# Cross-attention and expert FFN on eight cores: x loaded as two half-height transfers, and filler products between the first projections

## The chip, the cores and the metric

The kernel runs on all 8 NeuronCores of one Trainium2 chip, each on its own rows, with no exchange between them. The metric is the device time in microseconds of the slowest core.

## The reference

Four sequences of 256 rows and 128 columns; 16 heads of 8; 32 experts of width 64 in 4 groups, of which 8 are taken, and one shared expert of width 128.

```python
x = x + xattn(layernorm(x), ctx, ctx, mask, w_q, w_k, w_v, w_o, b_o)
x = x + ffn(layernorm(x), gate_w, gate_bias, expert_*, shared_*)

def xattn(query, key, value, mask, ...):
    Q, K, V = split_heads(query @ w_q.T), split_heads(key @ w_k.T), split_heads(value @ w_v.T)
    scores = where(mask == 0, -1e9, Q K^T / sqrt(8))
    return softmax(scores) V @ w_o.T + b_o
# ffn: sigmoid gate, top 2 of 4 groups, top 8 experts, silu(x wg) * (x wu) -> wd, weighted, plus the shared expert
```

Everything is float32. All that bears on the change is the beginning: the layernorm of x, and the projections to K, Q and V.

## The kernel before

Core c takes 128 of the 256 query rows of sequence c // 2, all 256 rows of the context, and all experts. Nothing is looped over tiles of rows: each tensor has its 128 rows on the 128 partitions. The order on each engine is written out by hand, one block per engine, with semaphores between them.

**Loads.** SyncE (SP) issues nine transfers one after the other (L230 to L238): x (64 KB), q_in (identity, two columns of coefficients, the first two groups of Q weights), the mask, r_in (the rest of the K and Q weights), v_in (V, output and gate weights), the rows (biases), and three of 1088 KB with the FFN's weights. ScalarE issues one, k_in (the transposed context and the first two groups of K weights, 256 KB, L526), and then loads its table of functions.

**The layernorm of x.** VectorE waits for x (L623), does its statistics (L624, L625) and adds epsilon (L626); POOL takes the power of -1/2 (L252); VectorE writes xn (L628); TensorE transposes it against the identity (L370); VectorE copies it as xnT (L666).

**TensorE.** `keep_awake` (L351) issues products of constant ones, 32 columns by 512, whose result nobody reads: 8 of them, into the bank o_ps, at the very start (L364). Then it waits for k_in and does K projection 0 (L367); waits for q_in and xn and transposes xn (L370); K projection 1 (L371); waits for xnT and does Q projections 0 and 1 (L373, L374); waits for r_in and does K projection 2 (L376); waits for v_in and does V, two products (L380). Each float32 product appears as two instructions. Behind them stand the scores: for each head a mask product (bias times identity in bfloat16, L289) that writes the bank, and the product of stacked Q and K on top (L295). Then come K projection 3, Q projections 2 and 3 and the pipeline over 8 units of 2 heads: scores, exponentials (ScalarE), transposes of the probabilities (L317) and their products with V (L345).

**K and Q stacks.** For each group of four heads ScalarE copies the projection out rounded (`k_high_part`, L532; `q_high_part`, L537), VectorE builds the stack from it and the remainder (`k_split`, L635; `q_split`, L642). The first scores wait for two stacks of each.

**POOL.** After the power it makes the mask's bias (L255) and then, when x and the rows are there, xb = x + b_o (L258 to L260), which is used after the attention.

The FFN follows the attention: TensorE works through gate, up and down products, VectorE chooses the experts meanwhile, and the result is stored.

Of the kernel before, what the change touches and what calls it, by code (L numbers as in the profile page):

```python
# [21 lines left out]
P = 128  # L22
# [27 lines left out]
ROUTED_SCALING = 2.5  # L50
FILL = -3.0e38
TAKEN = 3.0e38
WARM = 8


CTX0, WK0, KPACK = 0, S, S + FIRST * P
# [14 lines left out]
def build(nc, x, kpack, qpack, rpack, vpack, rows, mask, wgT, wuT, wdT, out):  # L71
    with ExitStack() as ctx:
        def sb(name, shape, dt=F32):
            return ctx.enter_context(nc.sbuf_tensor(name, shape, dt))

        def psum(name, shape):
            return ctx.enter_context(nc.psum_tensor(name, shape, F32))

        def sem(name):
            return ctx.enter_context(nc.semaphore(name))  # L80


        x_sb = sb("x_sb", [P, D])
# [57 lines left out]
        o_ps = psum("o_ps", [P, 512])  # L141
        m_ps = psum("m_ps", [P, 512])

        d_x, d_k, d_q = sem("loaded_x"), sem("loaded_k"), sem("loaded_q")
# [34 lines left out]
        def k_weights(t):  # L179
            return k_in[:, WK0 + t * P:WK0 + (t + 1) * P] if t < FIRST else r_in[:, WK1 + (t - FIRST) * P:WK1 + (t - FIRST + 1) * P]  # L180
# [4 lines left out]
        def k_place(t):  # L185

            return (s_ps[:, 2, 0:S], s_ps[:, 3, 0:S], t_ps[:, 1, 0:S], o_ps[:, 0:S])[t]
# [39 lines left out]

        @block.sync
        def _(sp):
            sp.dma_start(x_sb[:, :], x).then_inc(d_x, 16)  # L230
            sp.dma_start(q_in[:, :], qpack).then_inc(d_q, 16)
            sp.dma_start(mask_sb[:, :], mask).then_inc(d_mask, 16)
            sp.dma_start(r_in[:, :], rpack).then_inc(d_rest, 16)
            sp.dma_start(v_in[:, :], vpack).then_inc(d_v, 16)
            sp.dma_start(row_sb[:, :], rows.partition_broadcast(P)).then_inc(d_rows, 16)
            sp.dma_start(wg_sb[:, :], wgT).then_inc(d_wg, 16)
            sp.dma_start(wu_sb[:, :], wuT).then_inc(d_wu, 16)
            sp.dma_start(wd_sb[:, :, :], wdT).then_inc(d_wd, 16)  # L238
            sp.wait_ge(y_ready, 1)
            sp.dma_start(out, y_sb[:, :]).then_inc(stored, 16)  # L240
            sp.wait_ge(stored, 16)

        @block.gpsimd
        def _(pool):
            nc.gpsimd.memset(minus_half[:, :], -0.5)
            nc.gpsimd.memset(v_wide[:, :, :, :, :], 0.0)
            nc.gpsimd.memset(gscore[:, NG:10], FILL)
            nc.gpsimd.memset(gtake[:, 2:8], FILL).then_inc(pool_set, 1)

            pool.wait_ge(pool_set, 1)  # L250
            pool.wait_ge(var_ready, 1)
            nc.gpsimd.tensor_tensor(rstd[:, :], vareps[:, :], minus_half[:, :], ALU.pow).then_inc(rstd_ready, 1)  # L252

            pool.wait_ge(d_mask, 16)
            nc.gpsimd.tensor_scalar(bias[:, :], mask_sb[:, :], 0.0, MASKED, ALU.is_equal,  # L255
                                    ALU.mult).then_inc(bias_ready, 1)

            pool.wait_ge(d_x, 16)  # L258
            pool.wait_ge(d_rows, 16)
            nc.gpsimd.tensor_tensor(xb[:, :], x_sb[:, :], bo_rows, ALU.add).then_inc(xb_ready, 1)  # L260

            pool.wait_ge(xb_mean_ready, 1)
            nc.gpsimd.tensor_scalar(xb_centred[:, :], xb[:, :], xb_mean_var[:, 0:1], None,
                                    ALU.subtract).then_inc(xb_centred_ready, 1)
            pool.wait_ge(wo_mean_ready, 1)
            nc.gpsimd.tensor_scalar(wo_centred[:, :], wo, wo_mean_var[:, 0:1], None,  # L266
                                    ALU.subtract).then_inc(wo_centred_ready, 1)

            pool.wait_ge(var_ready, 2)
            nc.gpsimd.tensor_scalar(vareps2[:, :], mean_var2[:, 1:2], EPS, None, ALU.add).then_inc(vareps2_ready, 1)  # L270
            pool.wait_ge(vareps2_ready, 1)
            nc.gpsimd.tensor_tensor(rstd2[:, :], vareps2[:, :], minus_half[:, :], ALU.pow).then_inc(rstd_ready, 1)

            pool.wait_ge(up_copied, 1)
            pool.wait_ge(gate_ready, EARLY[0] + 1)
            nc.gpsimd.tensor_tensor(gw_sb[:, EARLY[0], :], gate[:, EARLY[0], :], up_sb[:, :], ALU.mult).then_inc(pool_gu_ready, 1)

            pool.wait_ge(wb_ready, 1)
            for k in range(3, NFG):
                count = FFN_GROUPS[k][1]  # L280
                pool.wait_ge(gate_ready, k + 1)
                nc.gpsimd.tensor_tensor(gw_sb[:, k, 0:count * P].rearrange("f (i t) -> f i t", t=P),  # L282
                                        gate[:, k, 0:count * P].rearrange("f (i t) -> f i t", t=P),
                                        wb[:, :].unsqueeze(1).broadcast_to([P, count, P]), ALU.mult).then_inc(gw_ready, 1)

        @block.tensor
        def _(pe):
# [63 lines left out]
            def keep_awake(count, bank):  # L351

                for _ in range(count):
                    nc.tensor.matmul(bank[0:ROWS, :], ones[:, 0:ROWS], ones, start=True, stop=True, skip_group_check=True)  # L354

            def k_proj(t):
                return nc.tensor.matmul(k_place(t), k_weights(t), ctxT, start=True, stop=True)  # L357

            def q_proj(t):
                return nc.tensor.matmul(q_place(t), q_weights(t), xnT[:, :],  # L360
                                        start=True, stop=True)


            keep_awake(WARM, o_ps[:, :])  # L364

            pe.wait_ge(d_k, 16)
            k_proj(0).then_inc(k_ps, 1)  # L367
            pe.wait_ge(d_q, 16)
            pe.wait_ge(xn_ready, 1)
            nc.tensor.transpose(m_ps[:, 0:P], xn[:, :], ident).then_inc(xnT_ps, 1)  # L370
            k_proj(1).then_inc(k_ps, 1)  # L371
            pe.wait_ge(xnT_ready, 1)
            q_proj(0).then_inc(q_ps, 1)  # L373
            q_proj(1).then_inc(q_ps, 1)  # L374
# [148 lines left out]

        @block.scalar
        def _(act):
            act.dma_start(k_in[:, :], kpack).then_inc(d_k, 16)  # L526

            nc.scalar.activation(tiny[:, :], ones[:, 0:1], ACT.Exp)
# [75 lines left out]
            for k, (_, count) in enumerate(FFN_GROUPS):  # L604
                act.wait_ge(g_ready, k + 1)
                nc.scalar.activation(gate[:, k, 0:count * P], g_bank(k)[:, 0:count * P], ACT.Silu).then_inc(gate_ready, 1)  # L606
                if k == 3:

                    act.wait_ge(early_wb_ready, 1)
                    nc.scalar.activation(wb[:, :], m_ps[:, 0:P], ACT.Copy).then_inc(wb_ready, 1)  # L610

        @block.vector
        def _(dve):
            chain = [0]

            def link(ins):

                chain[0] += 1
                ins.then_inc(dve_step, 1)
                dve.wait_ge(dve_step, chain[0])  # L620


            dve.wait_ge(d_x, 16)  # L623
            link(nc.vector.bn_stats(stats[:, :], x_sb[:, :]))  # L624
            link(nc.vector.bn_aggr(mean_var[:, :], stats[:, :]))  # L625
            nc.vector.tensor_scalar(vareps[:, :], mean_var[:, 1:2], EPS, None, ALU.add).then_inc(var_ready, 1)  # L626
# [219 lines left out]
```

## Time and profile before

| | us |
|---|---|
| median of 3 executions | 54.68 |
| all three | 45.4, 54.78, 54.68 |
| the profiled execution, slowest core's span (core 6) | 43.7 |
| spans of all cores | 42.4 to 43.7 |

| core 6 | busy us | share of the span |
|---|---|---|
| TensorE, products | 37.3 | 85% |
| TensorE, weight loads | 27.3 | 62% |
| VectorE | 25.2 | 58% |
| ScalarE | 19.2 | 44% |
| POOL | 9.9 | 23% |

The span runs from the first to the last instruction of a core; the time has the start and end of the program in it too. The three times differ by more than 9 us among themselves, and the profiled execution is a fourth one. In the profile PE is TensorE's products, PEld its weight loads, DVE VectorE, ACT ScalarE, and a "q" behind a name is the engine's sequencer, which issues DMAs. Products are pipelined, so a product's duration holds some overlap with its neighbours; the chain of waits counts only what each adds.

### The profile page before, as it was taken

The numbers are of one execution on the slowest core, as the hardware profiler recorded it, in microseconds if no ns is written. First come the engines' busy times: TensorE is split into PE (matmuls) and PEld (weight loads), VectorE is DVE, ScalarE is ACT, GpSimd is POOL, SyncE is SP. The second block draws the span as 40 slices with busy tenths as digits, with TensorE's granted clock in tenths as the row PEclk, the third lists the DMA queues.
The fourth block names the chain that finished last, engine by engine and source line by source line (L and its number), as shares of the span: only waits on it lengthen the run. The fifth ranks groups of instructions, "written<-read, shape, count | busy, mean of one in ns | idle before, by whom it ended". The sixth has DMA issues, their size and how long they took to land.

```text
span 43.7 us, 759 instructions; the slowest of 8 cores (42.4 to 43.7 us)
## 1 busy us (share of the span) xinstructions
PE 37.3 (85%) x265; PEld 27.3 (62%) x265; DVE 25.2 (58%) x70; ACT 19.2 (44%) x61; POOL 9.9 (23%) x19
## 2 busy tenths in 40 slices
PE   3997418999999999999999997999999679779900
PEld 1421205985546775556677676989999479579700
DVE  0000546644786999559559224224899899995020
ACT  0940031545561998699922420268995007000000
POOL 5600095040000500000002300510046006993000
PEclk9999998556999999999999999999999999999999
DMA  0049798999999996000000000000000000000002
GB/s 0 2 169 382 114 169 233 396 350 335 342 334 342 366 342 215 16 0 15 0 0 0 7 0 0 0 0 0 7 0 15 0 0 0 0 0 0 0 0 60
DMA packets 1588, 4.61 MB, mean 105 GB/s; under 512 B 176, under 2 KB 944, under 8 KB 1200
## 3 DMA queue, kind: packets, MB, share of 16 engines
q1 hardware_dynamic: 1440, 4.29, 32.4%
q10 hardware_dynamic: 144, 0.26, 1.6%
q8 instruction: 2, 0.03, 0.3%
q14 instruction: 2, 0.02, 0.1%
HBM read 4.49 MB, written 0.07 MB: 104 GB/s over the span
## 4 chain that ended last, share of the span: by engine, by line
PE 59%; DVE 21%; DMA 9%; issue 4%; POOL 1%; ACT 0%; DVEq 0%; POOLq 0%
PE t_ps L317 10%; DMA x_sb<-in_x 9%; PE o_ps L345 9%; PE s_ps L295 8%; PE o_ps L503 7%; PE s_ps L289 5%; PE t_ps L486 5%; DVE hid L729 4%; DVE gmask L757 2%; PE m_ps L360 2%; PE o_ps L380 2%; PE t_ps L357 2%; PE t_ps L360 2%; PE o_ps L357 1%; POOL rstd L252 1%
## 5 line engine op out<-in xcount | busy, mean ns | idle before, releaser
L554 ACT ACTIVATE prob<-s_ps,minus_top 128x256 f32<-128x256 f32 x16 | 7.4, 484 | 0.5 <-DVE minus_top L649 0.5
L654 DVE TENSOR_REDUCE minus_top<-s_ps 128x2 f32<-128x512 f32 x7 | 4.8, 688 | 1.2 <-PE s_ps L295 1.2
L317 PE MATMUL t_ps<-q_in,prob 128*128 128x128 f32 x30 | 5.0, 287 | 0.0
L503 PE MATMUL o_ps<-wd_sb,hid 128*128 128x128 f32 x34 | 4.5, 281 | 0.5 <-DVE hid L729 0.5
L462 PE MATMUL s_ps<-x2T,wg_sb 128*128 128x128 f32 x34 | 4.5, 277 | 0.0
L503 PEld LDWEIGHTS o_ps<-wd_sb,hid 128*128 128x128 f32 x34 | 4.0, 191 | 0.8 <-DVE hid L729 0.7
L295 PE MATMUL s_ps<-k_stack,q_stack 24*128 24x256 f32 x16 | 4.3, 340 | 0.0
L662 DVE COPY probT<-t_ps 128x512 f32<-128x512 f32 x5 | 3.4, 687 | 1.4 <-PE t_ps L317 1.4
L345 PE MATMUL o_ps<-probT,v_wide 128*32 128x128 f32 x64 | 4.2, 278 | 0.0
L295 PEld LDWEIGHTS s_ps<-k_stack,q_stack 24*128 24x128 f32 x16 | 2.5, 188 | 2.7 <-issue 2.6
L462 PEld LDWEIGHTS s_ps<-x2T,wg_sb 128*128 128x128 f32 x34 | 4.1, 192 | 0.0
L354 PE MATMUL o_ps<-const-bfloat16-1.0 128*32 128x512 bf16 x8 | 3.4, 605 | 0.8 <-PEq L838 0.8
L317 PEld LDWEIGHTS t_ps<-q_in,prob 128*128 128x128 f32 x30 | 3.1, 141 | 1.4 <-issue 0.8
L282 POOL TENSOR_TENSOR gw_sb<-gate,wb 128x256 f32<-128x256 f32 (+1 forms) x3 | 3.3, 1120 | 2.9 <-ACT wb L610 2.9
L554 ACT ACTIVATION_READ_ACCUMULATOR prob<-s_ps,minus_top 128x1 f32 x16 | 3.4, 216 | 0.0
L289 PE MATMUL s_ps<-bias,identb 128*128 128x512 bf16 (+1 forms) x9 | 3.4, 374 | 0.0
L345 PEld LDWEIGHTS o_ps<-probT,v_wide 128*32 128x32 f32 x64 | 2.6, 109 | 1.0 <-issue 0.7
L624 DVE BATCH_NORM_STATS2 stats<-x_sb 128x6 f32<-128x128 f32 x1 | 0.3, 295 | 4.6 <-DMA x_sb<-in_x 4.6
L606 ACT ACTIVATE gate<-s_ps 128x512 f32<-128x512 f32 (+2 forms) x6 | 2.6, 472 | 0.3 <-PE s_ps L462 0.3
L532 ACT ACTIVATE k_high<-s_ps 128x256 fp32r<-128x256 f32 x2 | 0.8, 384 | 4.5 <-PE s_ps L357 4.5
L266 POOL TENSOR_SCALAR wo_centred<-v_in,wo_mean_var 128x128 f32<-128x128 f32 x1 | 0.6, 604 | 8.8 <-DVE wo_mean_var L682 8.8
L354 PEld LDWEIGHTS o_ps<-const-bfloat16-1.0 128*32 128x32 bf16 x8 | 1.0, 138 | 2.4 <-issue 2.4
(121 smaller groups left out, 60.2 us busy)
## 6 DMA issues: line engine op xcount, KB each, us to landing
wg_sb<-in_wgT SPq DMA_DIRECT2D x1, 1088.0 KB, 8.3
wu_sb<-in_wuT SPq DMA_DIRECT2D x1, 1088.0 KB, 11.0
wd_sb<-in_wdT SPq DMA_DIRECT2D x1, 1088.0 KB, 14.0
k_in<-in_kpack ACTq DMA_DIRECT2D x1, 256.0 KB, 4.2
r_in<-in_rpack SPq DMA_DIRECT2D x1, 256.0 KB, 5.9
q_in<-in_qpack SPq DMA_DIRECT2D x1, 193.0 KB, 3.9
v_in<-in_vpack SPq DMA_DIRECT2D x1, 144.0 KB, 5.8
mask_sb<-in_mask SPq DMA_DIRECT2D x1, 128.0 KB, 3.6
```

The source lines that it names most:

```text
L282: nc.gpsimd.tensor_tensor(gw_sb[:, k, 0:count * P].rearrange("f (i t) -> f i t", t=P), gate[:, k, 0:count * P].rearrange("f (i t) -> f i t ...
L289: nc.tensor.matmul(place, identb[:, :], bias[:, :].unsqueeze(1).broadcast_to([P, heads, S]), start=True, stop=False, skip_group_check=True)
L295: return nc.tensor.matmul(s_place(u, i), q_stack[rows_of, t, :], k_stack[rows_of, t, :], start=False, stop=True, skip_group_check=True)
L317: last = nc.tensor.transpose(t_place(u, i)[:, c, :], prob[:, u % P_RING, i, c * P:(c + 1) * P], ident)
L345: last = nc.tensor.matmul(o_ps[ROWS * r:ROWS * (r + 1), 0:P], v_wide[:, c, slot, r, :], probT[:, u % P_RING, c, i * P:(i + 1) * P], start= ...
L354: nc.tensor.matmul(bank[0:ROWS, :], ones[:, 0:ROWS], ones, start=True, stop=True, skip_group_check=True)
L462: last = nc.tensor.matmul(g_bank(k)[:, i * P:(i + 1) * P], wg_sb[:, (first + i) * P:(first + i + 1) * P], x2T[:, :], start=True, stop=True)
L503: last = nc.tensor.matmul(o_ps[:, 0:D], hid[:, k, i * P:(i + 1) * P], wd_sb[:, first + i, :], start=(k == 0), stop=(k == NFG - 1 and i == ...
L554: nc.scalar.activation(prob[:, u % P_RING, i, :], s_place(u, i), ACT.Exp, bias=minus_top[:, h:h + 1], accum_out=z[:, h:h + 1]).then_inc(p_ ...
L606: nc.scalar.activation(gate[:, k, 0:count * P], g_bank(k)[:, 0:count * P], ACT.Silu).then_inc(gate_ready, 1)
L654: nc.vector.tensor_reduce(minus_top[:, UH * u:UH * (u + 1)], s_bank(u).rearrange("q (i k) -> q i k", k=S), AX.X, ALU.max, negate=True).the ...
L662: nc.vector.tensor_copy(probT[:, u % P_RING, :, :].rearrange("k c q -> k (c q)"), t_bank(u)).then_inc(pT_dve, 1)
```

## The change

x is loaded as two transfers of 64 rows: the lower half first on SP's queue, where all of x stood, the upper half first on ScalarE's queue, ahead of k_in. Both add 16 to the one semaphore, and its two readers wait for 32. TensorE does 9 products of ones at the start instead of 8, three more between K projection 0 and the wait for xn, and one between K projection 1 and the wait for xnT. All of them write the bank o_ps, which V's products overwrite later.

```diff
-WARM = 8
+WARM, FILL_COUNT = 9, 3
@@ sync
-            sp.dma_start(x_sb[:, :], x).then_inc(d_x, 16)
+            sp.dma_start(x_sb[0:P // 2, :], x[0:P // 2, :]).then_inc(d_x, 16)
@@ gpsimd
-            pool.wait_ge(d_x, 16)
+            pool.wait_ge(d_x, 32)
@@ tensor
             pe.wait_ge(d_k, 16)
             k_proj(0).then_inc(k_ps, 1)
+            keep_awake(FILL_COUNT, o_ps[:, :])
             pe.wait_ge(d_q, 16)
             pe.wait_ge(xn_ready, 1)
             nc.tensor.transpose(m_ps[:, 0:P], xn[:, :], ident).then_inc(xnT_ps, 1)
             k_proj(1).then_inc(k_ps, 1)
+            keep_awake(1, o_ps[:, :])
             pe.wait_ge(xnT_ready, 1)
@@ scalar
+            act.dma_start(x_sb[P // 2:P, :], x[P // 2:P, :]).then_inc(d_x, 16)
             act.dma_start(k_in[:, :], kpack).then_inc(d_k, 16)
@@ vector
-            dve.wait_ge(d_x, 16)
+            dve.wait_ge(d_x, 32)
```

## Rows read from the trace of the kernel before

**Rows 1.** Cores: span and mean granted TensorE clock.
```profile
core 1: 42.4 us, clock 1.000
...
core 6: 43.7 us, clock 0.961
core 7: 43.4 us, clock 1.000
```

**Rows 2.** The page, core 6: 40 slices, busy and granted clock in tenths.
```profile
PE   3997418999999999999999997999999679779900
...
PEclk9999998556999999999999999999999999999999
```

**Rows 3.** Timeline of TensorE, core 7: start, us, instruction, idle time before and its releaser.
```profile
5.21 1.22 PE L357 MATMUL s_ps<-k_in 128*128 128x256 f32 x2 [0.88 <-DMA k_in<-in_kpack]
6.67 0.45 PE L370 MATMUL m_ps<-q_in,xn 128*128 128x128 f32 x1 [0.24 <-DVE xn L628]
...
10.03 0.27 PE L289 MATMUL s_ps<-bias,identb 128*128 128x256 bf16 x1
```

**Rows 4.** Timeline of TensorE, core 6.
```profile
0.76 3.39 PE L354 MATMUL o_ps<-const-bfloat16-1.0 128*32 128x512 bf16 x8 [0.76 <-PEq L838]
4.93 0.70 PE L357 MATMUL s_ps<-k_in 128*128 128x256 f32 x2 [0.78 <-DMA k_in<-in_kpack]
6.71 0.30 PE L370 MATMUL m_ps<-q_in,xn 128*128 128x128 f32 x1 [1.07 <-DVE xn L628]
...
10.11 0.42 PE L289 MATMUL s_ps<-bias,identb 128*128 128x256 bf16 x1
```

**Rows 5.** Timeline of TensorE, core 1.
```profile
5.66 0.45 PE L370 MATMUL m_ps<-q_in,xn 128*128 128x128 f32 x1 [0.18 <-DVE xn L628]
5.91 0.78 PE L357 MATMUL s_ps<-k_in 128*128 128x256 f32 x2
...
9.02 0.27 PE L289 MATMUL s_ps<-bias,identb 128*128 128x256 bf16 x1
```

**Rows 6.** Chain of waits, core 6, first 12 us: start, us, what.
```profile
0.73 3.84 DMA x_sb<-in_x
...
7.00 0.50 PE s_ps L357 x2
...
9.46 0.85 PE o_ps L380 x4
...
11.45 0.32 PE s_ps L289
```

**Rows 7.** Chain of waits, core 3, first 12 us.
```profile
2.08 6.03 DMA r_in<-in_rpack
...
8.86 0.44 PE o_ps L380 x4
```

**Rows 8.** Timeline of TensorE, core 0.
```profile
5.98 0.45 PE L370 MATMUL m_ps<-q_in,xn 128*128 128x128 f32 x1 [0.50 <-DVE xn L628]
...
8.17 1.22 PE L357 MATMUL t_ps<-k_in,r_in 128*128 128x256 f32 x2
```

**Rows 9.** Chain of waits, core 7, first 12 us.
```profile
7.97 0.43 PE t_ps L360 x2
...
8.83 0.85 PE t_ps L357 x2
9.68 0.52 PE o_ps L380 x4
```

**Rows 10.** Timeline of TensorE, core 3.
```profile
6.57 0.39 PE L360 MATMUL m_ps<-xnT,q_in 128*128 128x128 f32 x2
...
8.16 0.70 PE L357 MATMUL t_ps<-k_in,r_in 128*128 128x256 f32 x2 [1.21 <-DMA r_in<-in_rpack]
```

**Rows 11.** Timeline of all engines, core 6: the issue of k_in.
```profile
0.72 0.39 ACTq L526 DMA_DIRECT2D k_in<-in_kpack  x1
```

**Rows 12.** The page's DMA issues, core 6: size and us to landing.
```profile
k_in<-in_kpack ACTq DMA_DIRECT2D x1, 256.0 KB, 4.2
...
out<-y_sb SPq DMA_DIRECT2D x1, 64.0 KB, 1.5
```

## Prediction, made before the changed kernel was run

> **What bounds the kernel now.** I read the spans first [rows 1]: the slowest core, 6, takes 43.7 us, the quickest 42.4, and all run one program, so the time is that of the core with the worst luck. The page's slices say that TensorE is busy in nine tenths of most of them, and that the granted clock dips once, in slices 7 to 10 [rows 2]. So TensorE is the bound, and the start decides when its dense part begins. To see how far that holds, set the start of the first mask product (L289) beside the span: 10.03 on core 7 (span 43.4), 10.11 on core 6 (43.7), 9.02 on core 1 (42.4) [rows 1, 3, 4, 5]. What follows takes 33.4, 33.6 and 33.4 us. So what the change can move is the time up to the first mask product, apart from the clock later on.
>
> Then the chain of waits over the start. On core 6 it starts with x (issued at 0.73, landed at 4.57), goes through statistics, POOL's power and xn to the transpose (L370) at 6.71, and from there through TensorE alone [rows 4, 6]. On core 3 it comes from r_in, which lands at 8.11, and just K projection 2 and V stand behind it [rows 7]. So there are two kinds of cores: on one x and a low clock set the start, on the other r_in does, and an earlier x is worth nothing there.
>
> The clock wants its own reading, because the spans' view gives 1.000 for core 7 [rows 1] where durations double: the pair of products of K projection 0 takes 1.22 us there and 0.70 on core 6 [rows 3, 4]. The first is the 1.2 GHz level, the second 2.4. I go by durations. Core 1, idle for only 0.18 us before its transpose, has 0.78 for the next pair: its clock rose in it [rows 5]. Core 0, idle for 0.50, still has 1.22 for the pair at 8.17 [rows 8]. Core 7, idle for 0.88 before K projection 0 and 0.24 before the transpose, has 0.85 in the chain for the pair at 8.83, and only then a quick V, 0.52 against core 6's 0.85 [rows 3, 6, 9]. Core 6 was high at 4.93, idled 0.78 and 1.07 us, and then comes the dip [rows 2, 4]. Core 3 idled 1.21 us for r_in and kept its clock: the pair behind took 0.70 [rows 10].
>
> **The change part by part.** x in halves: the upper half goes first on ScalarE's queue, so k_in is issued one issue later, 0.39 us [rows 11] and a gap of 0.04, together 0.43. x's halves no longer share the DMA engines with k_in's first 0.43 us. No row has half of x alone. Its landing is bounded by 3.84 us from issue, as now, and by the 1.5 of a transfer of the same 64 KB alone, though a store [rows 6, 12]: nothing gained to 2.3 us gained. (A loss would need the second queue's half to land after a whole x on the first; both are issued at 0.72.) I take 0.3, near the first, the nearer row. ScalarE's table load also moves by 0.43, and lies beside k_in's landing with over 2 us to spare. SP's queue has the same number of issues, so q_in, r_in and v_in stay where they are. POOL's add for xb waits for the rows, which are issued last of these, and the mask's bias stands ahead of it in POOL's queue, not behind.
>
> The Trainium skill, DMA: Bandwidth & Descriptors, section Rules for kernel authors, says that two transfers to disjoint partition halves share the same engines and bring nothing. By it x lands as now, and only k_in's delay is left. The sum below comes out the same by either, because x is no longer what the transpose waits for.
>
> k_in later: from 0 (if the engines and not the issue set its landing) to 0.9 (if q_in, now issued at the same moment, takes half of them while k_in moves: some 0.43 again). k_in takes 4.2 us to land and x 3.84 [rows 6, 12]: most of it is not transfer, so I take the issue's delay, 0.43. That is late next: k_in heads TensorE's queue, and the transpose, K projection 1 and both Q projections stand behind it, and behind those ScalarE's high parts and VectorE's stacks.
>
> The fills: three behind K projection 0, one behind K projection 1, and a ninth warm-up ahead. One costs 0.42 at the low clock (3.39 / 8 [rows 4]). At the high clock it is between 0.21 (half, an estimate) and 0.32 (the mask product of the same 512 columns [rows 6]); I take 0.21. The ninth warm-up ends at 4.4 to 4.6 and lies beside k_in's flight; where k_in has landed it costs 0.1 to 0.3.
>
> Core 6, the slowest: k_in 4.93 + 0.43 = 5.36; K projection 0, 0.50 [rows 6]; three fills, 0.63: the transpose can go at 6.5, with xn ready at 6.71 - 0.3 = 6.4. So TensorE, not x, starts it, 0.2 earlier than now. Transpose 0.30, K projection 1 0.50, fill 0.21: Q at 7.5, as now (7.00 + 0.50). If the clock came down here as now, nothing would be gained. But TensorE's idle time falls from 0.78 + 1.07 = 1.85 to 5.36 - 4.4 = 1.0, less than the 1.21 that core 3 bore, so I expect no dip. Then Q twice, each between 0.21 (half of 0.43 [rows 9]) and 0.39 [rows 10], taken as 0.33; K projection 2 0.50; V 0.44 [rows 7]: 7.5 + 1.6 = 9.1, with r_in in at 8.1, against V's end at 9.46 + 0.85 = 10.3 now. Core 6 gains 1.2 and goes to 42.5.
>
> Core 7, where k_in comes last (5.21 [rows 3]): K projection 0 at 5.64, 0.85 at the low clock, three fills 1.27: transpose at 7.8 against 6.67. Its own 0.45, K projection 1 0.85 and a fill 0.42: Q at 9.5 instead of 7.97 [rows 9]. By about then its clock has risen in the trace of now (0.52 for V at 9.68). The rest at the high level is 1.6: 11.1, against 10.2 now. Core 7 loses 0.9 and goes to 44.3. It pays because it still idles 5.64 - 4.6 = 1.0 with a low clock, more than the 0.50 after which core 0 was still low. Had its clock risen by 6.4, as on core 1, half-price fills would give Q at 8.0 and V's end at 9.6: 0.6 gained.
>
> Cores where k_in landed before the eight warm-ups ended (0, 1 and 3 among them): idle time ahead of the transpose is filled altogether. The fills end after xn, so some 0.4 is lost at the transpose where the clock is low, but it should be up by about 6.4, as on core 1. r_in then binds K projection 2, and behind it V ends 0.7 sooner than at the low level (0.50 + 0.44 against 1.22 and 0.4 more). They gain 0.3 to 0.6 where the clock was low, nothing on cores 1 and 3.
>
> **The sum** for the slowest core: 44.3 if one like core 7 occurs, 43.0 if none does, as the others come down. k_in lands late on two of the cores shown, so I expect one mostly, not always at full price, and take 43.9. Around the span lie 1.7 us: 45.4, the lowest of the three times, less 43.7. That gives 45.6. The other two times, 54.68 (the median) and 54.78, lie 9.3 us higher, and no core of the profiled execution shows anything of that length. The forecast is against 45.4, like with like: no change that can be told. (About 2% is what a measurement of this kernel can tell from no change.)
>
> **The rivals.** Slower: a core with a late k_in has its clock low right up to the scores. The place is K projection 0 to V. The price on core 7: Q at 9.5, then 0.43 + 0.43 + 0.85 + 0.85 [rows 6, 9] = 12.1 against 10.2, span 45.3, time 47.0. It decides once the clock of a core with k_in after about 5.2 rises later than 10.5. For it: two late landings now. Against it: with the fills TensorE never idles from 5.6 on, and all cores shown had risen by 9.7.
>
> Faster, the first: all cores are at the full clock by 6.4, or k_in is hardly later. The slowest takes 42.6 to 42.9, the time is 44.3 to 44.6. For it: cores 1 and 3 [rows 5, 10]. Against it: core 7's k_in.
>
> Faster, the second: the executions at 54.7 are the same trouble carried on. Dense TensorE work of some 9 us at the full clock costs 9.3 more at half of it. A core that waits for r_in while its clock is low could go on low; with the fills it has no such wait. Then the median falls from 54.7 to 45.6. For it: cores 0 and 7 are low until past 8.8 [rows 8, 9]. Against it: they did rise, and nothing was low after 11.
>
> The change does nothing: x is not on the path of a core like 3, and the fills lie in idle time. Time 45.4.
>
> **How the numbers follow.** The forecast, with the do-nothing case, executions at 54.7 staying as often as they were: 0.50, within 2%. Slower: 0.22. Faster, first 0.08 and second 0.20: 0.28. The level is a question of its own: 0.6 for a median near 45 (the forecast's own range is 44.3 to 47.0) and 0.4 for one still near 54.7, so a range that leaves out no more than 2 in 10 reaches from 44.3 to 55.0.
>
> **What would show it.** Right: k_in landing 0.4 later; the transpose started behind the fills and no longer by xn; no dip of the granted clock between 7 and 11 us on a core that was high early; the first mask product at 9.1 to 9.5 on most cores, near 11 on one with a late k_in; the span less that start still 33.4. Wrong: k_in landing where it did, a core low after 11 us, or a transpose still waiting for xn.

## The result and the profile after

| | before | changed |
|---|---|---|
| executions | 45.01, 45.40, 54.68, 54.78 | 48.55, 48.81, 49.00, 49.00 |
| median | 50.04 | 48.91 |
| profiled execution, slowest span | 43.7 | 46.8 |

The ratio of the executions in which no core loses some 9 us (two before, four of the changed kernel) is 1.080, with a 95% interval of 1.068 to 1.093: in such executions the change makes the kernel 8% slower, 3.6 us (the mean of the four less the mean of 45.01 and 45.40). It rests on two executions of the kernel before. The 54.7s are a matter of their own, and the experiments come back to them: they did not occur with the change. They weigh more than the 3.6 us. When both kernels were run again beside each other on one chip (after_again), the median over all executions was 49.29 for the changed kernel and 55.82 for the one before. So by the typical execution the change is a gain of some 6.5 us, and by the undisturbed ones, which the prediction was made against, a loss of 3.6.

The spans of the changed kernel:

```profile
core 0: 46.0 us, clock 0.961
core 1: 46.6 us, clock 1.000
core 2: 45.9 us, clock 0.963
core 3: 46.8 us, clock 0.964
...
core 5: 43.5 us, clock 1.000
```

Seven of eight cores take 45.4 or more. The chain of waits of core 3, the slowest (start us, us, what), answers to [rows 6] and [rows 7]:

```profile
1.34 6.40 DMA k_in<-in_kpack
...
7.79 1.20 PE s_ps L357 x2
8.98 1.39 PE o_ps L354 x3
10.37 0.41 PE m_ps L371
10.78 0.73 PE s_ps L357 x2
11.51 0.32 PE o_ps L354
```

The chain starts neither with x nor with r_in but with k_in, which lands at 7.74 us. The fillers follow directly, 1.39 + 0.32 us in the chain. TensorE's timeline, core 3 and then core 5, answers to [rows 3] and [rows 4]:

```profile
7.79 1.20 PE L357 MATMUL s_ps<-k_in 128*128 128x256 f32 x2 [3.12 <-DMA k_in<-in_kpack]
...
13.35 0.27 PE L289 MATMUL s_ps<-bias,identb 128*128 128x256 bf16 x1
```

```profile
5.91 0.70 PE L357 MATMUL s_ps<-k_in 128*128 128x256 f32 x2 [1.15 <-DMA k_in<-in_kpack]
...
9.59 0.71 PE L382 MATMUL o_ps<-v_in,k_in 128*128 128x128 f32 x4
10.14 0.27 PE L289 MATMUL s_ps<-bias,identb 128*128 128x256 bf16 x1
```

The first mask product is at 13.35 and 10.14 us, the spans are 46.8 and 43.5: the rest takes 33.4 both times, as before, and 33.4 or 33.5 on the six other cores. The whole loss lies ahead of the scores. K projection 0 starts at 5.9 to 7.8, before at 4.3 to 5.2. The clock dips here too (the page's clock row, core 3):

```profile
PEclk9999998556999999999999999999999999999999
```

What delays k_in shows in two places. The issues on the two queues, core 3:

```profile
0.73 0.55 SPq L230 DMA_DIRECT2D x_sb<-in_x  x1
0.74 0.57 ACTq L528 DMA_DIRECT2D x_sb<-in_x  x1
1.33 0.55 SPq L231 DMA_DIRECT2D q_in<-in_qpack  x1
1.34 0.71 ACTq L529 DMA_DIRECT2D k_in<-in_kpack  x1
```

A half of x takes 0.55 us to issue, where whole x took 0.38 on SP and k_in 0.39 on ScalarE's queue [rows 11]; k_in is issued 0.62 later, not 0.43. And the view by stretches (from and to in us, length, busy time and instructions of PE, PEld, DVE, ACT and POOL; granted clock, DMA share and GB/s in the last columns) shows a pause of all transfers, first the changed kernel, then the one before, core 3 both:

```profile
2.20:3.60 1.40, 1.40 (x5) 0.45 (x3) 0.45 (x2) 1.37 (x2) 0.00 (x0) 1.00 1.24 133
3.60:4.60 1.00, 1.00 (x3) 0.15 (x1) 0.23 (x3) 0.00 (x0) 0.55 (x1) 1.00 0.02 7
4.60:6.00 1.40, 0.06 (x1) 0.00 (x0) 0.29 (x1) 0.00 (x0) 0.00 (x0) 1.00 0.94 231
6.00:8.00 2.00, 0.21 (x1) 0.22 (x2) 0.23 (x1) 0.00 (x0) 0.00 (x0) 0.96 0.96 317
```

```profile
2.20:3.60 1.40, 1.40 (x5) 0.44 (x3) 0.00 (x0) 0.44 (x2) 0.00 (x0) 1.00 0.85 295
3.60:4.60 1.00, 1.00 (x3) 0.34 (x2) 0.63 (x3) 0.00 (x0) 0.12 (x1) 1.00 1.34 194
4.60:6.00 1.40, 1.33 (x5) 0.53 (x4) 0.59 (x3) 0.39 (x1) 0.52 (x2) 1.00 1.08 180
```

k_in on core 3 before, with its us from issue to landing:

```profile
k_in<-in_kpack ACTq DMA_DIRECT2D x1, 256.0 KB, 3.2
```

Before, 295 GB/s flow from 2.2 to 3.6, k_in among them, and it has landed at 3.9. With the change 133 flow, and from 3.6 to 4.6 only 7. That pause is 1.0 us of what k_in loses on core 3. From 4.6 to k_in's landing at 7.74 the rates shown add up to some 870 KB, over three times k_in's 256. So behind the pause k_in shared the engines with others: q_in landed at 6.3, the mask at 8.1, r_in at 8.7. How much the pause costs and how much the sharing was not separated. k_in lands 1.1 (core 5) to 3.8 us (core 3) later than on the same core before: 5.8 to 7.7 against 3.9 to 5.1.

### The profile page after: what moved, and what is told of

Same layout as the page of the kernel before. It is cut to its first block, busy times and chain, and to the rows that moved or that the text cites. A ratio compares the mean times of both kernels' runs of the same rounds, so it can differ in the third digit from the quotient of the medians.

```text
span 46.8 us, 770 instructions; the slowest of 8 cores (43.5 to 46.8 us)
## 1 busy us (share of the span) xinstructions
PE 39.1 (84%) x270; PEld 27.1 (58%) x270; DVE 25.0 (54%) x70; ACT 19.2 (41%) x61; POOL 9.9 (21%) x19
## 4 chain that ended last, share of the span: by engine, by line
PE 59%; DVE 17%; DMA 14%; issue 3%; ACTq 1%; ACT 0%; DVEq 0%
DMA k_in<-in_kpack 14%; PE t_ps L317 10%; PE o_ps L345 8%; PE s_ps L295 8%; PE o_ps L505 6%; PE s_ps L289 4%; PE t_ps L488 4%; PE s_ps L357 4%; DVE hid L732 4%; PE o_ps L354 4%; DVE gmask L760 2%; PE m_ps L360 2%; PE o_ps L357 1%; ACTq L528 1%; DVE gw_sb L739 1%
## 5 line engine op out<-in xcount | busy, mean ns | idle before, releaser
L354 PE MATMUL o_ps<-const-bfloat16-1.0 128*32 128x512 bf16 x13 | 5.7, 601 | 0.8 <-PEq L841 0.8
L357 PE MATMUL s_ps<-k_in 128*128 128x256 f32 x4 | 2.1, 638 | 3.1 <-DMA k_in<-in_kpack 3.1
L354 PEld LDWEIGHTS o_ps<-const-bfloat16-1.0 128*32 128x32 bf16 x13 | 1.6, 132 | 4.1 <-issue 4.1
L357 PEld LDWEIGHTS s_ps<-k_in 128*128 128x128 f32 x4 | 1.1, 331 | 3.9 <-DMA k_in<-in_kpack 3.9
```

## The experiments

Each edit is told against the kernel before unless it says otherwise. The kernel before was run beside each group on the same chip, seven times a group, and took 53.5 to 56.8 us in 27 of these 28 executions. "A lost core" below is one that takes some 48 to 56 us where the others take 42 to 47.

**Only the transfers; only the products.** The first is the changed kernel without its fillers, the second the changed kernel with whole x back on SP.

```diff
 e1: WARM = 8, no keep_awake between the projections; x in halves as in the change
 e2: WARM, FILL_COUNT = 9, 3 and one more; sp.dma_start(x_sb[:, :], x)
```

> Only the transfers of the change; the warm-up products are as before (8, and none between the projections). Theory A (k_in loses its place at the head of ScalarE's queue and is served behind q_in and a pause of the DMA engines): k_in still lands at 5.9 to 7.8 us from the span's start on every core, as in the changed kernel, instead of 4.0 to 5.2; the slowest span is 45.5 to 46.5 and the time 47.3 to 48.3. Theory B (the filler products are what costs, and k_in's lateness only moves idle time): span 43.5 to 44.3, time 45.2 to 46.0. The fills' share is then what is left to 48.9.

> Only the products of the change (9 warm-ups, 3 and 1 fills); x is loaded whole on SP as before. Theory A: k_in lands at 4.0 to 5.2 us as before; early cores keep a high clock, a late core pays up to 0.9; slowest span 43.0 to 44.3, time 44.8 to 46.0, within 2% of before. Theory B: the fills alone bring 46.5 or more. A third one: the executions at 54.7 do not occur with the fills, as they did in 2 of 4 executions of the kernel before.

The transfers alone (e1): k_in lands 5.2 to 6.7 us after issue, K projection 0 starts at 7.9 on the slowest core, and the one execution without a lost core took 47.61; the other three took 56.2 to 57.4. So the transfers bring some 2.4 of the 3.6 us and the fillers behind a late k_in the other 1.2 (47.6 to 48.8). That split rests on one execution, but the traces agree: from K projection 0 to the first mask product e1's cores take 4.0 to 4.6 us, the seven late cores of the changed kernel 5.3 to 6.7. Theory A holds. With the products alone (e2) k_in lands 3.3 to 4.0 us after issue, as before; in the profiled execution seven cores take 42.7 to 43.8, as before. Theory B is out as the main cause: the fillers cost nothing that shows while k_in is early. But all four executions took 54.3 to 55.6. Core 5 of the profiled one took 53.3. Its TensorE timeline, and its stretches:

```profile
8.81 0.70 PE L357 MATMUL t_ps<-k_in,r_in 128*128 128x256 f32 x2 [0.54 <-DMA r_in<-in_rpack]
10.38 0.71 PE L382 MATMUL o_ps<-v_in,k_in 128*128 128x128 f32 x4 [0.87 <-DMA v_in<-in_vpack]
10.93 0.27 PE L289 MATMUL s_ps<-bias,identb 128*128 128x256 bf16 x1
...
12.85 1.22 PE L357 MATMUL o_ps<-k_in,r_in 128*128 128x256 f32 x2
```

```profile
9.30:12.70 3.40, 2.53 (x12) 1.42 (x11) 1.33 (x3) 1.65 (x8) 0.45 (x1) 0.97 0.93 246
12.70:16.10 3.40, 3.40 (x11) 2.10 (x10) 1.74 (x5) 0.78 (x3) 0.00 (x0) 0.50 1.07 338
...
26.30:29.80 3.50, 3.50 (x21) 2.25 (x22) 1.69 (x3) 1.04 (x5) 0.00 (x0) 0.50 0.00 0
...
33.20:36.60 3.40, 3.40 (x46) 2.47 (x44) 0.87 (x3) 1.15 (x3) 0.03 (x1) 1.00 0.01 2
```

An execution near 55 looks like this. (The 54.7s of the kernel before itself were not among the profiled executions.) TensorE idles for r_in and v_in just ahead of the scores. The first mask product still runs at the high level (0.27), and some 1.6 us behind it the clock falls to half. It stays there, with TensorE busy in every stretch shown, until the FFN's products at 33.

**Where k_in stands.** k_in first on ScalarE's queue and x's half behind it; both halves on SP; k_in issued later with nothing ahead of it; whole x ahead of it.

```diff
 e3: act.dma_start(k_in) ; act.dma_start(x_sb[P // 2:P, :])
 e4: sp.dma_start(x_sb[0:P // 2, :]) ; sp.dma_start(x_sb[P // 2:P, :]) ; k_in first on act
 e5: + nc.vector.memset(scratch[:, :], 0.0).then_inc(late, 1)
     + act.wait_ge(late, 1)     # ahead of k_in; x whole on sp
 e6: act.dma_start(x_sb[:, :], x) ; act.dma_start(k_in) ; q_in first on sp
```

> Products as before; x in halves, but k_in is issued first on ScalarE's queue and the upper half of x behind it. Theory A: k_in lands at 4.0 to 5.2 again; the upper half of x lands some 0.5 to 1 us later than whole x does now (4.2 to 5.2), so the transpose waits for xn until about 7; span 43.5 to 44.5, time 45.2 to 46.2. Rival C (a transfer of 64 rows slows whatever is in flight beside it, wherever it stands): k_in lands after 5.9 here too and the time is above 47.

> Products as before; both halves of x go one after the other on SP's queue, k_in first on ScalarE's as before. q_in, the mask, r_in and v_in are issued one issue (0.4 to 0.5 us) later. Theory A: k_in lands at 4.0 to 5.0, x within 0.3 of before, r_in and v_in 0.4 later, and cores that wait for r_in lose that: time 45.2 to 46.0. Rival C (half-height transfers as such slow the rest): k_in after 5.9, time above 47.

> The kernel before, with k_in issued some 0.5 us later on ScalarE's queue (it waits for a VectorE memset of a scratch tile) and nothing ahead of it in that queue; x whole on SP. If lateness of the issue alone brings k_in into the pause of the transfers, it lands at 5.7 to 7.8 us from the span's start, as with the halves, and q_in and x are as before or earlier. If it takes a transfer ahead of it in its own queue, it lands at 4.4 to 5.6, the delay and nothing more.

> The kernel before with whole x (128 rows) moved to ScalarE's queue ahead of k_in; q_in is then first on SP. Place explains it: k_in at 5.7 to 7.8 as with the halves, q_in at 3.5 to 4.5, first mask product past 11 on most cores. The half height explains it: k_in at 4.4 to 5.6.

In e3 k_in lands 2.7 to 3.4 us after issue, by 4.1: rival C is out, a half beside k_in does not slow it. The one of four executions without a lost core took 46.09. In e4 k_in is as early (2.7 to 3.5), but now q_in is the one issued late, and it lands 3.9 to 5.7 after issue; TensorE waits up to 2.96 us for q_in or xn, and all five executions took 56.2 to 57.4, outside what I expected. e5 settles it. Its k_in issue and the landings, core 1:

```profile
1.42 0.38 ACTq L528 DMA_DIRECT2D k_in<-in_kpack  x1
```

```profile
k_in<-in_kpack ACTq DMA_DIRECT2D x1, 256.0 KB, 6.3
...
x_sb<-in_x SPq DMA_DIRECT2D x1, 64.0 KB, 2.2
```

Nothing stands ahead of k_in in its queue, it is issued 0.70 us later, and it lands 4.4 to 6.5 us after issue instead of 3.2 to 4.4: 1.0 to 3.8 us later all told, core by core, as with the change. The time was 47.96, in one execution. So the later issue alone does it, and neither the half height nor a transfer ahead of it in its queue is needed. e6 lies between: k_in, issued at 1.15, lands 3.4 (core 5) to 6.6 (core 4) after issue, and the one execution took 47.80. In e5 whole x, without k_in beside it, landed 1.8 to 2.4 us after issue, no later than the changed kernel's halves (1.9 to 2.1 and 2.2 to 3.2). So x came early because k_in was not beside it; halving it brought nothing. The Trainium skill (DMA: Bandwidth & Descriptors, Rules for kernel authors) advises against two transfers to disjoint partition halves, as they share the same engines. These landings agree.

**Is the pause made by the FFN weights?** Their issue begins at 3.6 us, where the pause is. SP waits for v_in ahead of them, on the kernel before (e12) and on the changed one (e13).

```diff
+            sp.wait_ge(d_v, 16)
             sp.dma_start(wg_sb[:, :], wgT).then_inc(d_wg, 16)
```

> The kernel before, but SP waits for v_in before it issues the three FFN weight transfers, which were issued at 3.6 to 5.6 us, just as the pause begins. If their issue or their traffic makes the pause, r_in lands at 5.5 to 6.5 instead of 7.3 to 8.6, v_in by 7, and the first mask product comes at 8.5 to 9.3; if the pause is there without them, r_in lands at 7.3 to 8.6 as before. The weights land by some 20 us and are needed at 27. Time of a core whose clock stays low 54 to 56, of the others 44.5 to 45.5.

> The changed kernel with the same wait on SP ahead of the weights. If the weights make the pause, k_in lands at 4.2 to 5.0, the issue's delay and nothing more, and the first mask product at 9.5 to 10.5. If they do not, k_in lands at 5.7 to 7.8 as in the changed kernel and the span is 46 to 48.

r_in lands 5.4 to 7.2 us after issue in e12 (5.3 to 6.3 before), k_in 4.7 to 6.4 in e13 (4.5 to 6.4 in the changed kernel); the times are 55.6 (median of four) and 49.59 (one execution). The pause is there without the weights: on core 3 of e13 the rate from 3.4 to 4.2 us was 21 and then 4 GB/s. What makes it stays open. In the changed kernel it comes some 2 us after the first bytes. The kernel before has a milder and later form of it (on core 3 the 194 and 180 GB/s above), which k_in has passed by then.

**Fillers in the gaps, transfers as before.** The digits are products of ones at the start, behind K projection 0, behind 1, ahead of the wait for r_in, ahead of the wait for v_in; the kernel before is 8, 0, 0, 0, 0.

```diff
 e7: 8, 0, 0, 3, 2      e8: 10, 2, 1, 3, 2     e15: 10, 2, 1, 2, 2
 e9: 10, 1, 0, 2, 1     e10: 10, 2, 0, 0, 1    e14: e8 and sp.wait_ge(d_v, 16) ahead of the weights
 e11: the changed kernel (9, 3, 1, 0, 0), k_in first on act and x's half behind it
```

> The kernel before with three filler products between Q projection 1 and the wait for r_in, and two between K projection 2 and the wait for v_in; 8 warm-ups, none elsewhere, transfers as before. Theory D (TensorE standing idle for r_in and v_in just ahead of the scores leaves the clock low when the scores begin, and it then stays low to the FFN): executions near 55 become rare, the others at 45 to 46.2. Rival (it is the early gaps, for k_in and xn, that decide): executions near 55 stay as frequent as before, where all 7 of the last 7 were. If cores stay low although the filled stretch is not broken, its length counts too.

> The kernel before with fillers in all four gaps: 10 warm-ups, 2 behind K projection 0, 1 behind K projection 1, 3 ahead of the wait for r_in, 2 ahead of the wait for v_in; transfers as before. Theory D: the clock is up by 8 us on every core and stays up; first mask product 9.3 to 10.3, slowest span 43.0 to 44.2, every execution at 44.8 to 46.0, so a median some 9 us below before and 3 below the changed kernel. Rival: a core that stays low as before, some executions at 54 to 56.

> The kernel before with 10 warm-ups, one filler behind K projection 0, none behind 1, two ahead of the wait for r_in, one ahead of the wait for v_in: four fillers fewer than with 10, 2, 1, 3, 2. Fillers cost 0.21 us each at the high clock where nothing is waited for: 0.4 to 0.8 us less, so 45.5 to 45.9, if the clock still holds. If the stretch is now broken on some core, executions at 47 (a late rise) or 54 and more come back.

> The kernel before with 10 warm-ups, two fillers behind K projection 0 and one ahead of the wait for v_in, none ahead of the wait for r_in. Theory D: TensorE waits for r_in again (0.2 to 0.9 us on several cores), so some executions at 53 or more; the rest 45.2 to 45.8. If it is the early gaps that decide, none at 53.

> The changed kernel with the two transfers on ScalarE's queue exchanged: k_in first, then the upper half of x. Theory A: k_in lands by 4.0, and TensorE is past Q projection 1 by 8.5. Theory D: it then waits for r_in or v_in on most cores, so cores stay low again: some executions at 54 to 56, the rest 45 to 46.5. Rival E (the fills alone keep the clock, the late k_in is pure loss): no execution above 50 and a median of 45 to 46.

> The changed kernel once more, on this chip, beside the kernel before. Theory D (an unbroken stretch of projections and fillers up to the scores, long enough, has the clock high when the scores begin): no execution above 50, median 48.5 to 49.2, while the kernel before stands at 54.7 to 56.8 in most. If the four undisturbed executions were luck, one in two or more is at 54 to 58.

> Fillers 10, 2, 1, 3, 2 with the wait on SP ahead of the weights. If the weights make the pause: no idle time of TensorE for r_in or v_in anywhere, the clock up on every core, first mask product 9.9 to 10.6 by the fillers alone, 45.5 to 46.3. If they do not: as with the fillers alone, 46.1 to 46.4. No execution above 50 by either.

> Fillers 10, 2, 1, 2, 2: one fewer ahead of r_in than the set that had no disturbed execution. If a break for r_in is what decides, some core now idles 0.2 to 0.9 us there and one execution in four or so is at 53 or more; otherwise 45.9 to 46.2.

| | executions | of them above 50 | the others |
|---|---|---|---|
| before, all | 32 | 29 | 45.01, 45.40, 48.18 |
| changed, both times | 9 | 0 | 48.55 to 49.86 |
| e1, changed transfers only | 4 | 3 | 47.61 |
| e2, changed products only | 4 | 4 | none |
| e3 | 4 | 3 | 46.09 |
| e4 | 5 | 5 | none |
| e5, e6, e13, one each | 3 | 0 | 47.96, 47.80, 49.59 |
| e12 | 4 | 3 | 45.11 |
| e11, changed, k_in first | 4 | 3 | 45.83 |
| e7 | 5 | 0 | 45.90 to 47.06 |
| e8 | 4 | 0 | 46.13 to 46.42 |
| e9 | 4 | 2 | 45.45, 45.99 |
| e10 | 4 | 2 | 44.93, 46.31 |
| e14 | 6 | 0 | 46.09 to 46.40 |
| e15 | 4 | 0 | 45.99 to 46.22 |

e11 and e1 tell most. With k_in early (2.9 to 3.4 us after issue) the same fillers leave three of four executions at 54.6 to 55.7 (e11): rival E is out. But with k_in late and no fillers three of four are above 50 too (e1; e5 and e6, with one execution each, were not). So neither part of the change keeps the clock reliably by itself; with both there was no lost core in nine executions. In the changed kernel r_in and v_in had landed by the time TensorE came to them. In e11's profiled execution core 4 took 53.9; TensorE, core 4:

```profile
10.84 0.71 PE L382 MATMUL o_ps<-v_in,k_in 128*128 128x128 f32 x4 [1.82 <-DMA v_in<-in_vpack]
...
13.18 1.20 PE L357 MATMUL o_ps<-k_in,r_in 128*128 128x256 f32 x2
```

e7 fills only these two late gaps and has no execution above 50 in five, beside six of seven for the kernel before: filling the late gaps is enough. On its five cores with spans of 44.8 to 45.2 the clock was low for the three fillers (1.42 to 1.46 us) and rose only behind them. Core 4:

```profile
8.16 1.46 PE L354 MATMUL o_ps<-const-bfloat16-1.0 128*32 128x512 bf16 x3
9.56 1.22 PE L357 MATMUL t_ps<-k_in,r_in 128*128 128x256 f32 x2
...
11.79 0.27 PE L289 MATMUL s_ps<-bias,identb 128*128 128x256 bf16 x1
```

Theory D, as I had put it, holds only in part. Ten cores of the profiled executions were lost. Eight of them had waited for r_in or v_in. The other two had not: core 2 of e1 (55.6) never idled from K projection 0 to the first mask product, and core 5 of e4 (54.4) had waited only for q_in. TensorE, core 2 of e1:

```profile
7.94 1.22 PE L357 MATMUL s_ps<-k_in 128*128 128x256 f32 x2 [3.74 <-DMA k_in<-in_kpack]
...
12.57 0.42 PE L289 MATMUL s_ps<-bias,identb 128*128 128x256 bf16 x1
```

Nor does a wait always cost the clock (core 3 before: 1.21 us, kept [rows 10]). And the clock was not always low when the scores began: four of the ten lost cores (e2's core 5, e11's 2 and 4, e9's 7) were at the high level then and fell 1.6 to 2.3 us later. What the fillers do, ending the wait or adding work of their own ahead of the scores, was not separated. From K projection 0 to the first mask product e1's lost core took 4.64 us, as did four of its cores that were not lost; the changed kernel takes 5.3 to 6.8 us on its cores with a late k_in. e9 and e10, with fewer fillers, lose a core in half of their executions. e14 gives the same as e8: the weights' issue doesn't matter here either. e8 came out at 46.1 to 46.4, above the 44.8 to 46.0 that I expected: two fillers move what follows by some 0.54 us (8.56 to 9.10 in the lines below), more than the 0.21 each that I had taken. The changed kernel run again (after_again) had its median at 49.29, just above the 48.5 to 49.2 expected, and no execution above 50.

e15 has the lowest median of all runs, 46.07, beside 55.91 for the kernel before on the same chip (seven executions), and against 49.29 for the changed kernel on another chip. TensorE of its slowest core, 0, with no idle time, and the attention's stretch:

```profile
0.76 4.42 PE L354 MATMUL o_ps<-const-bfloat16-1.0 128*32 128x512 bf16 x10 [0.76 <-PEq L842]
5.14 1.22 PE L357 MATMUL s_ps<-k_in 128*128 128x256 f32 x2
...
8.56 0.61 PE L354 MATMUL o_ps<-const-bfloat16-1.0 128*32 128x512 bf16 x2
9.10 0.70 PE L357 MATMUL t_ps<-k_in,r_in 128*128 128x256 f32 x2
9.73 0.61 PE L354 MATMUL o_ps<-const-bfloat16-1.0 128*32 128x512 bf16 x2
...
10.82 0.27 PE L289 MATMUL s_ps<-bias,identb 128*128 128x256 bf16 x1
```

```profile
11.00:27.00 16.00, 16.00 (x133) 10.52 (x133) 11.01 (x24) 10.55 (x42) 1.22 (x2) 1.00 0.46 151
```

It pays for its safety: the first mask product is at 10.8, in the profiled execution of the kernel before at 9.0 to 10.1, and 46.07 is 0.7 to 1.1 above the 45.0 and 45.4 of its quickest executions. Four executions are few to call it free of lost cores; with e8 and e14, which have one filler more, there is no lost core in fourteen.

## Why the prediction was wrong

**The step that failed** is "k_in later", taken as 0.43 us between 0 and 0.9. It was 1.1 to 3.8. I argued that most of k_in's flight is not transfer and moves along unchanged. But k_in had landed early because its bytes went out ahead of the pause and of the other loads. Issued 0.6 to 0.7 us later (the change, e5) it stands in the pause and then shares the engines with q_in, the mask and r_in. A row had a sign of it: r_in took 6.03 us to land [rows 7] where k_in took 4.2 [rows 12], though both are 256 KB, and I did not ask why, or look at the rate over time. The issue's delay itself was mis-sized too, 0.62 and not 0.43.

**The forecast that followed**, 45.6 and "no change that can be told", fell with it. The 48.9 us measured lies in the stated range only because that reached to a second level, and near neither level. Put 7.79 for core 7's 5.64 into its sum and it gives 11.1 + 2.15 = 13.3 for V's end; core 3 had its first mask product at 13.35. So the sum's structure was sound and its first term wrong, though some terms behind it erred both ways: on core 3 K projection 0 took 1.20 and not 0.85, K projection 1 0.73 and not 0.85.

**Point by point.** The rest behind the first mask product, 33.4: right. TensorE behind k_in and the fillers sets the transpose, not xn: right, and it is why the earlier x gave nothing. x's gain, 0.3: 0.5 on core 3 (3.6 to 3.1), from a loss of 0.1 to a gain of 1.2 over the cores, off the path either way. Fillers at 0.42 low and 0.21 to 0.32 high, of which I took 0.21: 1.39 for three (1.27 in the sum) and 0.32 for one in the chain. No dip of the clock on a core that was high early: wrong on six cores, as TensorE idled for k_in 1.75 to 3.12 us on the seven late ones instead of 1.0. "With the fills TensorE never idles from 5.6 on": right, but from 7.8 on.

**The rivals.** The slower one had the right sign and in the main another cause: it gave 47.0 through a low clock up to the scores. On core 3 the clock rose during K projection 1 (0.73 in the chain), and k_in had cost the time. On core 1 the rival's cause was there as well: k_in had landed by 6.5, but K projection 2 still took 1.06 at 11.88, and its span is 46.6. The second faster one read the 54.7s rightly as a clock that stays low, with the wait for r_in as one way in, and they vanished with the change, so that the median over all executions did fall, from 55.8 to 49.3 on one chip. But it credited the fillers alone. e2 and e11 show that fillers in the early gaps don't do it by themselves, and e1 that the late k_in doesn't either; the two together do, at 3.6 us a time. It also left the level at 45.6.

## What to carry to other kernels

When a first load is put behind anything, don't move its landing by the issue's delay: look at the rate over time behind the present landing, and at how long the next transfer of the same size takes; what is issued a little later may be served much later. In a kernel like this one, try filler products first in the last gaps ahead of the stretch where the clock is lost; in earlier gaps they did not keep it, and they were free only where TensorE would have waited anyway (nothing in e2, some 1.2 us behind the late k_in). Count executions over several rounds before believing a median whose executions come in two groups, and say which group a ratio speaks of.

## What the runs showed of the hardware

- In the changed kernel all transfers of core 3 nearly stop for about 1 us some 2 us after their first bytes (7 GB/s from 3.6 to 4.6 us), and with the FFN weights held back too (e13, 21 and 4 GB/s from 3.4 to 4.2). What makes it wasn't found.
- A load of 256 KB issued 0.70 us later (e5) landed 1.0 to 3.8 us later on the eight cores.
- Issuing a half of x (64 rows) took 0.55 us, whole x (128 rows) 0.38.
- Through the attention of e2's core 5 TensorE was busy 3.40 of 3.40 us in stretch after stretch at a granted clock of 0.50, for about 20 us, before the clock rose. That is not so on every core: on core 5 of e12 it rose at 22 us, in the middle of the attention (span 49.3). And a clock of 1.00 when the scores begin is no guarantee (the four cores above). On the seven cores that stayed low to the FFN, what follows the first mask product took 42.4 to 43.4 us instead of 33.4.
